# Two layers of masked attention on one core: one ring of six PSUM banks becomes four banks for scores and two for the other work

### What is the reference?

```python
H0, D0 = 4, 64            # heads of the first layer and their width
H1, D1 = 8, 32            # heads of the second

def attention_0(h, adj, Wq, Wk, Wv, Wo, bo):              # h: (16, 512, 256)
    q, k, v = (split_heads(h @ W) for W in (Wq, Wk, Wv))  # (16, 4, 512, 64)
    sim = einsum('bhid,bhjd->bhij', q, k) * 64 ** -0.5
    attn = softmax(where(adj, sim, -max))
    return merge_heads(einsum('bhij,bhjd->bhid', attn, v)) @ Wo + bo

def attention_1(h, adj, map_w, map_b, q_w, q_b, k_w, k_b, gcn_map_w, gcn_map_b, gcn_W):
    sm = adj                                              # True masks a pair out
    keep = ~sm[..., 0:1]
    m = h @ map_w.T + map_b
    n = m / norm(m)                                       # by head of 32
    cos_adj = einsum('bhsd,bhtd->bhst', n, n) * ~sm > 0.1
    q, k = m @ q_w.T + q_b, m @ k_w.T + k_b               # by head of 32
    p = softmax(where(sm, -1e10, q @ k.T / sqrt(32))) * keep
    a = cos_adj * p
    sem_h = h @ gcn_map_w.T + gcn_map_b
    return relu((a @ sem_h) @ gcn_W.T / (a.sum(-1) + 1))

x = x + attention_0(relu(layernorm(x)), adj, ...)
x = x + attention_1(relu(layernorm(x)), adj, ...)
```

### Which lines change?

The six banks of the ring become two sets: four banks (`score_bank`) are taken in turn by scores and cosines, two (`work_bank`) by the fills. A score or cosine waits for the reader of the score or cosine four takings back, whatever fills came between. A fill waits for the reader of the fill two back, whatever scores came between. The two banks of `turn`, the order of instructions on every engine and all arithmetic stay as they are.

```diff
--- before.py
+++ after.py
@@ -30,8 +30,9 @@
 HEAD_SLOTS = {-2: 12, -1: 2 * STEPS, 0: 30}
 PROB_RING = 7
 TURN_RING = 9
-BANKS = 6
+WORK_BANKS = 2
 WARM_TURNS, WARM_TURNS_BETWEEN = 56, 10
+SCORE_BANKS = 4
 
 LAG_COS, LAG_SELECT, LAG_TURN, LAG_PV = 2, 2, 5, 7
 
@@ -186,9 +187,10 @@
             engine = "dve" if t in self.split_by_dve or t in self.whole_by_dve else EMPTIES.get(t[0], "act")
             emptied[engine] += 1
             self.out[t] = engine, emptied[engine]
-
-
-        self.score_ring, self.cos_ring, self.task_ring, self.ring_users = {}, {}, {}, []
+        assert all(len(here) <= WORK_BANKS for here in self.fills)
+
+
+        self.score_ring, self.cos_ring, self.ring_users = {}, {}, []
         for a in range(total):
             u = self.unit_at[a]
             if u and not (u.kind == "X" and u.j == 1):
@@ -199,9 +201,6 @@
             if u and u.kind == "Y":
                 self.cos_ring[u.nth] = len(self.ring_users)
                 self.ring_users.append(("cos", u))
-            for key in self.fills[a]:
-                self.task_ring[key] = len(self.ring_users)
-                self.ring_users.append(("task", key))
 
     def slot(self, k, s):
         return self.first[k] + s
@@ -303,8 +302,9 @@
         def bank(name):
             return ctx.enter_context(nc.psum_tensor(name, [P, BANK], F32))
 
-        ring_bank = [bank(f"ring{i}") for i in range(BANKS)]
+        score_bank = [bank(f"score{i}") for i in range(SCORE_BANKS)]
         turn_bank = [bank("turn0"), bank("turn1")]
+        work_bank = [bank(f"work{i}") for i in range(WORK_BANKS)]
 
         blocks_zeroed, ident_zeroed, consts_made = sem("blocks_zeroed"), sem("ident_zeroed"), sem("consts_made")
         raw_loaded = [sem("wq_loaded"), sem("wk_loaded"), sem("wv_loaded"), sem("rest_loaded")]
@@ -458,15 +458,19 @@
 
             def take_ring(m):
 
-                if m >= BANKS:
-                    what, u = plan.ring_users[m - BANKS]
-                    if what == "task":
-                        wait_out(pe, *u)
-                    elif what == "score":
+                if m >= SCORE_BANKS:
+                    what, u = plan.ring_users[m - SCORE_BANKS]
+                    if what == "score":
                         pe.wait_ge(masked, u.n + 1)
                     else:
                         pe.wait_ge(picked, u.nth + 1)
-                return ring_bank[m % BANKS]
+                return score_bank[m % SCORE_BANKS]
+
+            def take_work(task):
+                n = plan.bank_no[task]
+                if n >= WORK_BANKS:
+                    wait_out(pe, *plan.by_bank[n - WORK_BANKS])
+                return work_bank[n % WORK_BANKS]
 
             def product_in_parts(dst, stat, mov, first, last):
                 for n, (a, b) in enumerate(((0, 0), (0, 1), (1, 0))):
@@ -586,7 +590,7 @@
 
             def fill(key):
                 task, g, part = key
-                dst = take_ring(plan.task_ring[key])
+                dst = take_work(key)
                 if task == "pv":
                     last = times_values(dst, g, part)
                 elif task in ("fold", "fold_bias"):
@@ -654,7 +658,7 @@
                 if u.chunk == 0 and u.j == 0:
                     dve.wait_ge(masks_made[layer], QT * u.graph + u.tile + 1)
                 r = u.n % PROB_RING
-                nc.vector.tensor_tensor_reduce(out=prob[:, r, :], in0=ring_bank[plan.score_ring[u.n] % BANKS][:, :],
+                nc.vector.tensor_tensor_reduce(out=prob[:, r, :], in0=score_bank[plan.score_ring[u.n] % SCORE_BANKS][:, :],
                                                in1=(mask0, mask1)[layer][:, u.tile, :], scale=-(C0, C1)[layer], scalar=BIG,
                                                op0=ALU.add, op1=ALU.min, accum_out=row_min[:, r:r + 1]).then_inc(masked, 1)
 
@@ -666,7 +670,7 @@
                 else:
                     r = u.n % PROB_RING
                     dve.wait_ge(cos_ready, u.nth + 1)
-                    nc.vector.scalar_tensor_tensor(out=prob[:, r, :], in0=ring_bank[plan.cos_ring[u.nth] % BANKS][:, :],
+                    nc.vector.scalar_tensor_tensor(out=prob[:, r, :], in0=score_bank[plan.cos_ring[u.nth] % SCORE_BANKS][:, :],
                                                    scalar=COS_MIN, in1=prob[:, r, :], op0=ALU.is_gt, op1=ALU.mult,
                                                    accum_out=picked1[:, u.chunk, u.tile, u.j:u.j + 1]).then_inc(picked, 1)
 
@@ -703,7 +707,7 @@
             def empty(key):
                 task, g, part = key
                 dve.wait_ge(bank_filled, plan.bank_no[key] + 1)
-                src = ring_bank[plan.task_ring[key] % BANKS]
+                src = work_bank[plan.bank_no[key] % WORK_BANKS]
                 src_tiles = src[:, :].rearrange("p (t d) -> p t d", t=2)
                 if task == "fold_bias" and part == FOLD_GCN_B:
                     nc.vector.tensor_copy(mv_bias[:, 1], src[:, 0:dim]).then_inc(emptied, 1)
```

### What did one profiled run look like?

How to read it: one execution, slowest core, us unless ns; L and a number is a source line. 1 busy time by engine, 2 the same in 40 slices (tenths; PEclk the granted TensorE clock), 3 DMA queues, 4 the chain that set the end, 5 groups by cost and what they waited for, 6 DMA issues and landing times.

```text
span 1495.9 us, 42774 instructions
## 1 busy us (share of the span) xinstructions
PE 1451.1 (97%) x15214; PEld 1137.9 (76%) x15214; DVE 1082.1 (72%) x3417; ACT 1130.1 (76%) x2693; POOL 886.9 (59%) x1188
## 2 busy tenths in 40 slices
PE   8998999999999999999999999999999999998897
PEld 7666778787877878778777877878778777776775
DVE  5555767777777767867777776777867777777797
ACT  3555787878778787787878777787777878777687
POOL 4665756748476583757747475584747747463620
PEclk9999999999999999999999999999999999999999
DMA  4105232243223334232243313334232243313260
GB/s 141 30 2 222 104 138 90 115 156 128 116 74 128 128 125 156 99 125 76 114 156 128 129 64 121 131 125 156 100 129 71 114 156 128 128 51 139 82 240 16
DMA packets 88960, 173.19 MB, mean 116 GB/s; under 512 B 12464, under 2 KB 55984, under 8 KB 88752
## 3 DMA queue, kind: packets, MB, share of 16 engines
q1 hardware_dynamic: 88080, 168.36, 30.4%
q10 hardware_dynamic: 672, 2.10, 0.4%
HBM read 27.81 MB, written 8.39 MB: 24 GB/s over the span
## 4 chain that ended last, share of the span: by engine, by line
PE 81%; issue 5%; SPq 4%; ACT 3%; POOL 3%; DVE 2%; DMA 1%; POOLq 0%; DVEq 0%; ACTq 0%
PE ring L473 19%; PE turn L457 19%; PE ring L486 8%; PE ring L524 8%; PE ring L496 8%; PE ring L530 6%; PE ring L491 6%; PE ring L608 4%; PE ring L457 3%; SPq L371 3%; ACT prob L791 2%; DMA stacks<-parts 1%; ACT prob_t L800 1%; DVE prob L657 1%; SPq L373 1%
## 5 line engine op out<-in xcount | busy, mean ns | idle before, releaser
L657 DVE CUSTOM_DVE_ANT_0 prob<-ring,mask_sb 128x512 f32<-128x512 f32 x768 | 522.7, 683 | 278.4 <-PE ring L486 204.8
L791 ACT ACTIVATE prob<-prob,row_min 128x512 f32<-128x512 f32 x768 | 559.8, 729 | 89.6 <-DVE row_min L657 85.0
L800 ACT COPY prob_t<-turn 128x512 f32<-128x512 f32 x768 | 446.7, 583 | 230.3 <-PE turn L457 227.8
L457 PE MATMUL turn<-ident,prob 128*128 128x128 f32 x3072 | 465.6, 274 | 15.0 <-POOL prob L975 7.5
L457 PEld LDWEIGHTS turn<-ident,prob 128*128 128x128 f32 x3072 | 374.2, 141 | 121.9 <-issue 28.9
L669 DVE SCALAR_TENSOR_TENSOR prob<-ring,prob 128x512 f32<-128x512 f32 x512 | 350.5, 686 | 6.8 <-ACT prob L791 4.6
L975 POOL TENSOR_SCALAR prob<-prob,sum 128x512 f32<-128x512 f32 x256 | 176.6, 693 | 229.7 <-DVE sum L665 221.2
L491 PE MATMUL ring<-stacks 128*128 128x512 f32 x512 | 232.2, 454 | 2.9 <-DMA stacks<-parts 2.9
L496 PE MATMUL ring<-stacks 128*128 128x512 f32 x512 | 224.2, 441 | 0.0
L496 PEld LDWEIGHTS ring<-stacks 128*128 128x128 f32 x512 | 96.3, 190 | 92.6 <-issue 59.1
L791 ACT ACTIVATION_READ_ACCUMULATOR prob<-prob,row_min 128x1 f32 x768 | 148.9, 194 | 0.0
(11 more groups left out here) (106 smaller groups left out, 1991.1 us busy)
## 6 DMA issues: line engine op xcount, KB each, us to landing
stacks<-parts SPq DMA_DIRECT2D x378, 256.0 KB, 2.5
stacks<-parts SPq DMA_DIRECT2D x252, 128.0 KB, 2.4
tok<-x_dram SPq DMA_DIRECT2D x16, 512.0 KB, 3.9
adj_raw<-adj_dram SPq DMA_DIRECT2D x32, 256.0 KB, 4.8
x_kept<-x_dram SPq DMA_DIRECT2D x16, 512.0 KB, 4.2
out_dram<-x_kept SPq DMA_DIRECT2D x16, 512.0 KB, 3.2
stacks<-parts ACTq DMA_DIRECT2D x6, 256.0 KB, 4.0
stacks<-parts ACTq DMA_DIRECT2D x4, 128.0 KB, 3.9
```

Source lines behind the costliest of these rows:

```text
L457: return nc.tensor.transpose(dst, src, ident[:, :])
L657: nc.vector.tensor_tensor_reduce(out=prob[:, r, :], in0=ring_bank[plan.score_ring[u.n] % BANKS][:, :], in1=(mask0, mask1)[layer][:, u.tile ...
L791: nc.scalar.activation(prob[:, r, :], prob[:, r, :], ACT.Exp, bias=row_min[:, r:r + 1], scale=-1.0, accum_out=total).then_inc(exped, 1)
L800: nc.scalar.copy(prob_t[:, u.n % TURN_RING].rearrange("p c q -> p (c q)"), turn_bank[u.n % 2][:, :]).then_inc(turn_copied, 1)
```

### How fast was the old version?

| | |
|---|---|
| median of 3 runs | 1499.46 us (1497.68 to 1499.47) |
| profiled execution, its own time | 1497.68 us |
| span of the profiled execution | 1495.9 us |
| granted TensorE clock, mean | 0.996 of full speed |
| TensorE matmul (PE) busy | 1451.1 us, 97% |
| TensorE weight load (PEld) busy | 1137.9 us, 76% |
| VectorE (DVE) busy | 1082.1 us, 72% |
| ScalarE (ACT) busy | 1130.1 us, 76% |
| GpSimd (POOL) busy | 886.9 us, 59% |
| chain that ended last | PE 81%, issue 5%, SyncE's queue 4%, ACT 3%, POOL 3%, DVE 2%, DMA 1% |

### What was predicted before the run?

The prediction took TensorE to bound the kernel where the change acts. It summed 11 us for fills plus 2 us for scores minus 3 us of old waits to +10 us, about 1510 us, range 1500 to 1527.

### Faster or slower?

The edit cost 0.66% of the run time.

The changed kernel took 1508.91 us in the median (1508.33 to 1509.99, 4 runs) beside 1499.47 us for the kernel before: a ratio of 1.0066, 95% interval 1.0052 to 1.0082, so 9.4 us more. The profiled execution took 1509.9 us, its span is 1508.1 us.

What follows compares the result with a forecast made beforehand.

Steps and rivals of the forecast that it cites:

- TensorE's pauses go into the time: In the steady state TensorE bounds the kernel, busy 39.36 of 40 and 43.97 of 44 us, so its pauses are paid.
- The fills: At the run `v0`, `v0`, `finish`, `h1_turn`, `h1_turn`: new waits of 0.32 and 0.39 us a body, about 11 us in all.
- The scores: Score banks seldom bind, as turns already wait for work three slots back; 2 us where VectorE is late after side tasks.
- The 3 us taken back: Old waits ending with a ring bank's reader, the largest 5.4 and 4.6 us, were to give back 3 us.
- The total: Over the whole kernel: 11 + 2 - 3 = +10 us, so about 1510 us.
- The other side: New waits fall into existing slack, scores feed VectorE earlier, old waits go: 1493 us; chance of faster 0.08.

### Why the prediction had the time right and the shares wrong

**The main cause.** The kernel got 9.4 us slower (ratio 1.0066) because TensorE, which bounds it, stands longer for banks of PSUM. A score now waits for the reader of the score or cosine four takings back, a fill for the reader of the fill two back; where fills and scores lie close together both used to lean on something older, six takings back in a mixed ring. With the score waits alone added to the kernel before, its ring kept, the ratio was 1.0027 (1502.99 us beside 1498.66), with the fill waits alone 1.0038 (1505.46 us). The sum of the two losses, 0.65%, is the measured 0.66%. Each of these two kernels adds waits of one kind and nothing else, so it is shown that the waits make the loss.

**That TensorE's pauses go into the time: right at slots 10 and 22, not at slot 34.** The prediction took it that a pause of TensorE is paid, since it was busy 43.97 of 44 us in the steady state before. Of a delay of 0.29 us at slot 22 of each 48-slot body 0.25 us stayed. When one VectorE operation was moved behind the mask that this score waits for, the delay went in every body and the ratio to before fell from 1.0066 to 1.0044. Of the delay of 1.03 us at slot 34 all but 0.01 us was given back by the end of slot 36.

**The fills: right place, sized too high.** The prediction read two new waits at the run `v0`, `v0`, `finish`, `h1_turn`, `h1_turn`, 0.32 and 0.39 us, and summed them to 11 us. The first came out at 0.34 us of idle weight load, 0.26 us of delay. The second was read at the old start of the second `h1_turn`; but the first wait pushes that start, while the reading of `finish` stays where it was, and of the 0.39 us only about 0.1 was left. The trace of the changed kernel shows 0.40 us a body in all, and the fill waits alone cost 5.7 us (interval 3.9 to 7.5), not 11.

**The scores: sized too low.** The prediction put 2 us on them, on the ground that a turn already waits for work three slots back. That bound is looser than the new one: a Y score can lean on a mask two slots back. In the trace it binds where VectorE has a side task ahead of that mask: three small operations on the row factors ahead of slot 4 (a cosine is delayed, 0.10 us net at slot 6), the emptying of `mv` at slot 19 (0.29 us at slot 22), the two operations of `finish` at slot 31 (1.03 us at slot 34). For the last two it was tried: with the side task moved behind the mask the wait went. The score waits alone cost 4.0 us (interval 2.7 to 5.4). The delays in their trace, 0.41 us a body, would make an estimated 5.7 us over 14 bodies; the difference is of the size by which the wait of slot 42 varies from one execution to the next, and stays open. Three score banks in place of four, with three for the fills, made the kernel 4.0% slower than before, with 41.9 us of waits of Y scores for masks.

**The 3 us taken back: not found.** The prediction took them out of two old waits, 5.4 us of a transpose behind a mask and 4.6 us of `pv` behind `stage`. Neither was there to be won. Of the 5.4 us, 2.6 us is one weight load in body 1, whose matmul waits 2.4 us for GpSimd's `tok_v`; the rest is 13 times 0.21 us at the `h0_turn` of slot 34, for the mask of slot 32. The changed kernel waits for that very mask at the score of the same slot, ahead of the turn and the `h0_turn`. And `pv` of slot 36 takes the bank of the `h0_turn` of slot 34 under both rules, as six takings back in the ring and as two fills back now: this wait the change leaves as it is. It shrank from 7.7 to 4.7 us on the weight loads because the new 1.03 us stands ahead of it, and with the score waits alone added to the old ring it shrank to the same 4.7 us. With the emptying of `finish` moved behind the mask of slot 32, the 1.03 us went, `pv` behind `stage` came back (6.2 us on the matmuls) beside a new wait of 0.5 us for GpSimd in slot 36, and the kernel took 1508.59 us, as long as the changed one.

**The total: right by cancelling.** Errors of -5 us on the fills, +2 us on the scores and +3 us on the return leave 9.7 us beside the forecast 10 and the measured 9.4. That they cancel is luck.

**The other side.** The forecast's way to a faster kernel, 1493 us, had the new waits fall into slack that is there already. That happened, at slot 34 alone.

**How deep the rotation has to be.** The Trainium skill, "Perfetto Trace Analysis", section "Matmuls", says that independent matmul groups should rotate through different PSUM banks so that one's evacuation overlaps the next one's matmuls. The trace agrees, in that a shorter rotation overlaps less: with four banks for scores the matmuls of Y scores waited 12.1 us for masks, with three 41.9 us. All eight banks were in use each time, two of them for the turns; with the other six as one ring, as 4 + 2 and as 3 + 3 the kernel took 1499, 1509 and 1560 us.

### What carries over to other kernels?

When a buffer ring is cut, read for every taking how far back its reader now stands, and look first at the places where the reader's engine has a side task just ahead of that read. Where old waits are counted as a gain, look up for each which read it rests on and whether the new rule still asks for it. Sum new waits along the new timeline, not each on the old one: an early wait moves the later starts and eats the next wait, and here a new wait ahead of old ones mostly replaced them. The length of a wait in the list is therefore no price; the difference of the two traces, instruction by instruction over a whole body, comes nearer to one.

### What did the runs show that I had not expected?

- The loss is uneven in the depth: the waits of four score banks cost 4.0 us, three score banks (with a third bank for the fills) 61 us.
- The largest new wait, 1.03 us a body at slot 34, was nearly free, while 0.29 us a body at slot 22 has no line of its own in the list of waits and was kept but for 0.04 us.
- The wait of the turn of slot 42 for GpSimd's `prob` varies from nothing to 3.5 us between bodies and executions. It adds up to 9.3 us over the 14 bodies before the change and 9.1 us after, but to 7.5 us with the score waits alone and 12.6 us with the fill waits alone, and so blurs profiled spans that are compared by their sum. What sets its length was not settled.
